# Context attention in a decoder layer: the query path runs two tiles ahead, the slot is cut into four equal segments, and the rounded keys come in two F32R parts instead of three BF16 parts

**Profiler page.** One profiled execution on the slowest core, in us unless ns is written; L12 is line 12 of the kernel. 1 busy time (PEld: TensorE's weight loads), 2 busy tenths in 40 slices (PEclk: granted clock), 3 DMA queues, 4 the chain that ended last, 5 costly groups with the idle time before them and its releaser, 6 DMA issues. The chain is left out here.

```text
span 3669.9 us, 61958 instructions
## 1 busy us (share of the span) xinstructions
PE 3289.4 (90%) x19461; PEld 2609.6 (71%) x19492; DVE 2174.6 (59%) x4623; ACT 1897.3 (52%) x4646; POOL 1613.5 (44%) x3076
## 2 busy tenths in 40 slices
PE   6799999999999999999897888799789999964992
PEld 3688888888888888888784444588667777762441
DVE  4577677776776767666634777555275575621223
ACT  3576776767767676676313555444354454530110
POOL 2677778777777777776400000255430000004103
PEclk8899999999999999999998999899999999976996
DMA  4122222222222222223531000233362112063325
GB/s 112 52 73 60 73 56 64 71 63 70 67 64 70 62 72 57 64 68 85 173 103 70 15 11 14 73 115 112 103 229 92 46 46 92 0 200 129 121 92 157
DMA packets 428042, 302.15 MB, mean 82 GB/s; under 512 B 130896, under 2 KB 348368, under 8 KB 426736
## 3 DMA queue, kind: packets, MB, share of 16 engines
q1 hardware_dynamic: 422768, 283.74, 26.2%
q0 software_dynamic: 5120, 16.78, 1.4%
HBM read 190.75 MB, written 109.71 MB: 82 GB/s over the span
## 5 line engine op out<-in xcount | busy, mean ns | idle before, releaser
L634 PE MATMUL gd_PJ<-xn_lead,gd_w_rest 128*128 128x512 f32 x1024 | 421.7, 412 | 0.0
L634 PE MATMUL gd_PJ<-xn_lead,gd_w_lead 128*128 128x512 f32 x1024 | 403.3, 394 | 0.0
L634 PE MATMUL gd_PJ<-xn_rest,gd_w_lead 128*128 128x512 f32 x1024 | 402.0, 393 | 0.0
L1076 POOL TENSOR_TENSOR gd_T<-gd_T,gd_prod 32x14 f32<-32x14 f32 (+6 forms) x896 | 317.1, 354 | 70.2
L1073 POOL TENSOR_TENSOR gd_prod<-gd_L,gd_T 32x14 f32<-32x14 f32 (+6 forms) x896 | 291.8, 326 | 70.2
L799 DVE SCALAR_TENSOR_TENSOR gd_conv<-gd_pre,gd_cur_a,gd_conv 128x512 f32<-128x512 f32 x384 | 296.1, 771 | 10.2 <-ACT gd_conv L957 3.4
L634 PEld LDWEIGHTS gd_PJ<-xn_lead,gd_w_lead 128*128 128x128 f32 x1024 | 193.7, 189 | 43.7
L634 PEld LDWEIGHTS gd_PJ<-xn_lead,gd_w_rest 128*128 128x128 f32 x1024 | 194.5, 190 | 37.7
L634 PEld LDWEIGHTS gd_PJ<-xn_rest,gd_w_lead 128*128 128x128 f32 x1024 | 194.7, 190 | 35.3
L2598 POOL MEMSET ms_rank<- 128x1 f32 x8 | 0.3, 99 | 485.1 <-POOLq L55 485.1
L1490 POOL TENSOR_TENSOR xt_xt<-x_xres,x_bpb 128x512 f32<-128x512 f32 x16 | 20.4, 1277 | 428.2 <-DVE xt_y L1706 304.4
(11 more groups left out here) (409 smaller groups left out, 9063.0 us busy)
## 6 DMA issues: line engine op xcount, KB each, us to landing
turned_queries_keys<-f_wq SPq DMA_DIRECT2D x16, 1280.0 KB, 6.0
x_wo<-decay_sums SPq DMA_DIRECT2D x64, 256.0 KB, 3.8
triangles<-gd_Lo SPq DMA_DIRECT2D x64, 256.0 KB, 3.5
gd_W<-turned_image SPq DMA_DIRECT2D x64, 256.0 KB, 2.9
gd_T<-inverse_image SPq DMA_DIRECT2D x64, 256.0 KB, 3.4
gated_outputs<-gd_og SPq DMA_DIRECT2D x64, 256.0 KB, 2.8
go_ogt<-gated_outputs SPq DMA_DIRECT2D x16, 1024.0 KB, 5.9
sa_qT<-turned_queries_keys SPq DMA_DIRECT2D x16, 1024.0 KB, 5.6
```

Of the source, the lines that this page charges most:

```text
L634: mm = pe.matmul(bank, w_parts[wp][:, j, k, :], rhs, start=(k == 0 and wp == 1), stop=(k == KT - 1 and wp + xp == 0))
L1076: nc.gpsimd.tensor_tensor(T16[:, rows, 0:j], T16[:, rows, 0:j], prod[:, rows, 0:j], ALU.subtract).then_inc(solving, 1)
```

**Old kernel.**

| what | value |
|---|---|
| time, median of 3 runs | 3675.05 us (3671.47 to 3675.52) |
| the profiled execution | 3671.75 us, span 3669.9 us |
| busy over the whole span | PE 90%, DVE 59%, ACT 52%, POOL 44% |
| mean granted TensorE clock | 0.955 of full speed |
| first and last instruction of the 16 output additions of this stage | 2020.2 us and 2315.0 us |
| a DMA read of 1024 KB, issue to landing (median of one group) | 5.6 us |

**Computes.**

```python
q = (x @ Wq + bq).reshape(1, B * N, H, hd)          # x: the layer-normed tokens; H = 16, hd = 32
kv = (cond @ Wkv + bkv).reshape(1, -1, 2, H, hd)    # 4 x 64 = 256 context positions
...
q = _fq_sym(q, axis=-1)       # round(q / s) * s, s = max|q| / 127 of each token and head
k = _fq_sym(k, axis=-1)
v = _fq_sym(v, axis=2)
attn = jnp.einsum('bhqd,bhkd->bhqk', q, k)
attn = jax.nn.softmax(attn.astype(jnp.float32), axis=-1)
attn = _fq_unsigned(attn, axis=-1)    # s = max / 255
...
```

**Modification.** The queries of a tile are multiplied one slot earlier (tile t + 2 in slot t) and its input is turned a slot earlier still (tile t + 3). Quantising is split: bias and absolute maximum (`biased`) stand in the middle of VectorE's slot, the rest (`quantise`) near its end. On TensorE the products with Wq and Wp are each cut into two halves, and scores, halves of products and transposes alternate in four similar segments; the last values product of a tile moves to the next slot. VectorE's maxima of group 1 of the next tile move to the end of the slot before. The copy of turned probabilities of group 1 goes from VectorE to ScalarE. The keys stand as two F32R parts, rounded and remainder, and the turned queries are F32R too, so each group takes four matmuls. Wq is loaded at the start of `cross_tiles` instead of in `delta_out`.

```diff
-            sp.wait_ge(turned, NG)
-            sp.dma_start(wq, X["Wq"].rearrange("(k p) n -> p k n", p=P)).then_inc(xw_in, 16)
...
-            for part in range(3):
-                nc.gpsimd.memset(kbd[:, part], 0.0).then_inc(zeroed, 1)
-            pool.wait_ge(zeroed, 3)
+            for part in range(2):
+                nc.gpsimd.memset(kbd[:, part].bitcast(F32), 0.0).then_inc(zeroed, 1)
+            pool.wait_ge(zeroed, 2)
             pool.wait_ge(kT_ready, 2)
-            for part in range(3):
-                if part > 0:
-                    pool.wait_ge(reduced, part * GH)
-                for j in range(GH):
-                    rows = slice(j * XD, (j + 1) * XD)
-                    nc.gpsimd.tensor_copy(kbd[rows, part, :, j * KEYS:(j + 1) * KEYS], kT[rows, :, :]).then_inc(part_ready, 1)
-                if part < 2:
-                    pool.wait_ge(part_ready, part * GH + GH)
-                    for j in range(GH):
-                        rows = slice(j * XD, (j + 1) * XD)
-                        nc.gpsimd.tensor_tensor(kT[rows, :, :], kT[rows, :, :], kbd[rows, part, :, j * KEYS:(j + 1) * KEYS],
-                                                ALU.subtract).then_inc(reduced, 1)
-            pool.wait_ge(part_ready, 3 * GH)
-            pool.wait_ge(xw_in, 64)
+            for j in range(GH):
+                rows = slice(j * XD, (j + 1) * XD)
+                nc.gpsimd.tensor_copy(kbd[rows, 0, :, j * KEYS:(j + 1) * KEYS], kT[rows, :, :]).then_inc(part_ready, 1)
+            pool.wait_ge(part_ready, GH)
+            for j in range(GH):
+                rows = slice(j * XD, (j + 1) * XD)
+                nc.gpsimd.tensor_tensor(kbd[rows, 1, :, j * KEYS:(j + 1) * KEYS], kT[rows, :, :],
+                                        kbd[rows, 0, :, j * KEYS:(j + 1) * KEYS].bitcast(F32), ALU.subtract).then_inc(part_ready, 1)
+            pool.wait_ge(part_ready, 2 * GH)
...
+        wq = sb("wq", [P, KT, DIM])
...
+        qT = sb("qT", [P, 2, GR, P], F32R)
...
-            slot(0, 0, 0, False, True)
-            with eng.Fori(0, TILES // 2 - 1) as i:
-                slot(i * 2 + 1, i, 1, True, True)
-                slot(i * 2 + 2, i + 1, 0, True, True)
-            slot(TILES - 1, TILES // 2 - 1, 1, True, False)
+            last = TILES - 1
+            slot(0, 0, 0, last)
+            with eng.Fori(0, (TILES - 4) // 2) as i:
+                slot(i * 2 + 1, i, 1, 3)
+                slot(i * 2 + 2, i + 1, 0, 3)
+            for t in range(TILES - 3, TILES):
+                slot(t, t // 2, t % 2, last - t)
...
+            sp.dma_start(wq[:, :, :], X["Wq"].rearrange("(k p) n -> p k n", p=P)).then_inc(wq_in, 16)
...
-            def queries(t):
-                pe.wait_ge(xT_ready, t + 1)
-                for k in range(KT):
+            def queries(t, ks):
+                if ks[0] == 0:
+                    pe.wait_ge(xT_ready, t + 1)
+                for k in ks:
                     mm = pe.matmul(psQ[:, :], xT[:, k, :], wq[:, k, :], start=(k == 0), stop=(k == KT - 1))
-                mm.then_inc(q_sum, 1)
+                if ks[-1] == KT - 1:
+                    mm.then_inc(q_sum, 1)
...
                 for half in range(2):
                     cols = slice(half * DIM, (half + 1) * DIM)
-                    for part in range(3):
+                    for part in (1, 0):
                         mm = pe.matmul(psS[g % 2][:, :, :].rearrange("p h n -> p (h n)")[:, cols], qT[:, par, g, :],
-                                       kbd[:, part, g, cols], start=(part == 0), stop=(part == 2))
+                                       kbd[:, part, g, cols], start=(part == 1), stop=(part == 0))
                 mm.then_inc(s_sum, 1)
...
-            def project(t):
-                pe.wait_ge(oT_ready, t + 1)
-                for g in range(GR):
+            def project(t, gs):
+                if gs[0] == 0:
+                    pe.wait_ge(oT_ready, t + 1)
+                for g in gs:
                     mm = pe.matmul(psQ[:, :], oT[:, g, :], wp[:, g, :], start=(g == 0), stop=(g == GR - 1))
-                mm.then_inc(y_sum, 1)
-
-            def slot(t, i, s, prev, nxt):
+                if gs[-1] == GR - 1:
+                    mm.then_inc(y_sum, 1)
+
+            lower, upper = range(0, KT // 2), range(KT // 2, KT)
+
+            def slot(t, i, s, left):
+                prev = not first(t)
                 pe.wait_ge(exp_done, t * GR + 1)
                 scores(t, s, 2)
                 if prev:
-                    pe.wait_ge(qT_ready, t + 1)
-                    turn_o(t - 1)
+                    values(t - 1, 3)
                 turn_p(t, 0)
-                if nxt:
+                if left > 1:
                     if prev:
-                        pe.wait_ge(oT_ready, t)
-                    turn_x(t + 1)
+                        pe.wait_ge(y_ready, t)
+                    queries(t + 2, lower)
+                if left > 0:
+                    turn_q(t + 1)
+
+                pe.wait_ge(exp_done, t * GR + 2)
+                scores(t, s, 3)
                 pe.wait_ge(o_ready, t + 1)
                 values(t, 0)
-                pe.wait_ge(exp_done, t * GR + 2)
-                scores(t, s, 3)
                 turn_p(t, 1)
-                if nxt:
-                    if prev:
+                if left > 1:
+                    queries(t + 2, upper)
+                if left > 0:
+                    pe.wait_ge(qT_ready, t + 2)
+                if prev:
+                    turn_o(t - 1)
+
+                if left > 0:
+                    pe.wait_ge(exp_done, t * GR + 3)
+                    scores(t + 1, 1 - s, 0)
+                if prev:
+                    if left > 1:
+                        pe.wait_ge(qf_ready, t + 3)
+                    else:
                         pe.wait_ge(y_ready, t)
-                    queries(t + 1)
+                    project(t - 1, lower)
                 values(t, 1)
                 turn_p(t, 2)
-                if prev:
-                    if nxt:
-                        pe.wait_ge(qf_ready, t + 2)
-                    project(t - 1)
-                if nxt:
-                    turn_q(t + 1)
-                values(t, 2)
-                if nxt:
-                    pe.wait_ge(qT_ready, t + 2)
-                    pe.wait_ge(exp_done, t * GR + 3)
-                    scores(t + 1, 1 - s, 0)
-                turn_p(t, 3)
-                if nxt:
+
+                if left > 0:
                     pe.wait_ge(exp_done, t * GR + 4)
                     scores(t + 1, 1 - s, 1)
-                values(t, 3)
+                if prev:
+                    project(t - 1, upper)
+                values(t, 2)
+                turn_p(t, 3)
+                if left > 2:
+                    turn_x(t + 3)
 
             pe.wait_ge(ident_in, 16)
             pe.wait_ge(ident_ready, 1)
             turn_x(0)
-            queries(0)
+            pe.wait_ge(wq_in, 16)
+            queries(0, range(KT))
+            turn_x(1)
+            pe.wait_ge(xT_ready, 2)
             turn_q(0)
+            pe.wait_ge(qf_ready, 1)
+            queries(1, range(KT))
             pe.wait_ge(qT_ready, 1)
+            turn_x(2)
             scores(0, 0, 0)
             scores(0, 0, 1)
             tiles(pe, slot)
+            values(TILES - 1, 3)
             turn_o(TILES - 1)
-            project(TILES - 1)
+            pe.wait_ge(y_ready, TILES)
+            project(TILES - 1, range(GR))
...
-            def slot(t, i, s, prev, nxt):
+            def slot(t, i, s, left):
+                prev = not first(t)
                 exps(t, s, 0)
+                if left > 1:
+                    copy_xT(t + 2)
+                if prev:
+                    copy_p(t - 1, 3)
                 exps(t, s, 1)
+                if left > 0:
+                    copy_qT(t + 1, 1 - s)
+                exps(t, s, 2)
                 if prev:
                     copy_oT(t - 1)
-                if nxt:
-                    copy_xT(t + 1)
-                exps(t, s, 2)
+                copy_p(t, 1)
                 exps(t, s, 3)
-                if nxt:
-                    copy_qT(t + 1, 1 - s)
-                copy_p(t, 3)
 
             copy_xT(0)
+            copy_xT(1)
             copy_qT(0, 0)
             tiles(act, slot)
+            copy_p(TILES - 1, 3)
             copy_oT(TILES - 1)
 
...
             def normalise(t):
+                if not first(t):
+                    dve.wait_ge(x_turned, t)
                 nc.vector.tensor_copy(st[:, 0:1], mean[:, bass.ds(t, 1)])
...
-            def quantise(t, par):
-
+            def biased(t):
                 dve.wait_ge(q_sum, t + 1)
                 nc.vector.tensor_tensor(qf[:].rearrange("p h d -> p (h d)"), psQ[:, :], bqb[:, :], ALU.add).then_inc(qf_ready, 1)
                 dve.wait_ge(qf_ready, t + 1)
                 nc.vector.tensor_reduce(am[:, :], qf[:], AX.X, ALU.max, apply_absolute_value=True).then_inc(am_ready, 1)
+
```

(119 more changed lines are left out.)

**After the run.** The kernel now needs 1.6% less time.

The changed kernel takes 3617.18 us (median of 4 runs, 3612.63 to 3619.06) against 3674.96 us before: a ratio of 0.9843, 95% interval 0.9826 to 0.986, 57.8 us less. The forecast was 3635 us, 40 us less, with 3616 to 3657 as its range, so the time lies near the lower end of it. The profiled execution of the changed kernel, the fastest of its four, has a span of 3610.8 us, before 3669.9 us.

A forecast was written before the change was run, and what follows sets the result against it. No engine saturated: a loop through TensorE, VectorE and ScalarE bounds the stage, with a quantising chain in it. Gain 45 - 8 (longer start) + 3 (lighter last slots) = 40 us, so 3635 us, range 3616 to 3657.

The forecast's parts named there:

- TensorE at about 15.0 us a tile: Context attention stage: TensorE's busy time was to fall from 16.6 to about 15.0 us a tile through shorter scores.
- VectorE at about 15.1: Context attention stage: moving one copy to ScalarE was to take 0.6 us a tile from VectorE, from 15.7 to about 15.1.
- TensorE's 1.6 us from the shorter scores alone: Scores on TensorE: four F32R matmuls for six BF16, 0.22 us apart, save about 0.4 us a group, 1.6 a tile.
- 1.5 to 2.5 us for waits: Steady tile: idle time expected to remain, from the query product's sum before the bias and Exp of group 3.
- 45 us from 15 tiles: Steady slots: a tile of about 17.3 us, 3.0 less than 20.29, over 15 slots gives 45 us.
- 8 us of longer start: Stage start: second query product, second quantising before the first maxima and late load of Wq cost 8 us.
- 3 us back from lighter last slots: Stage end: the lighter last two slots return 3 of the 8 us put on the longer start.
- way to the other side: Stage loop: orders lock, product halves precede awaited scores, tile stays 20.3 us, about 3682 us; slower by over 0.2%: 0.03.

**Why the prediction was right in direction and range, and low by a third.**

The kernel went from 3675.0 to 3617.2 us. The prediction said 3635 us, with 3616 to 3657 as range.

**The main cause is the new order of work in the context attention.** A slot is one pass of an engine's loop, and a tile's step is the time from one output addition to the next. In the kernel before, the scores of the next tile waited for a quantising chain of the same slot; VectorE waited 28.8 us for scores and TensorE 21.1 us for Exp in 200 us of the steady stretch. With the queries prepared two tiles ahead and the two products cut into halves, these waits are 4.8 and 5.0 us, and a tile takes 16.92 instead of 20.29 us. With the new order but the old three BF16 key parts a tile took 17.49 us and the kernel 3629.1 us (ratio 0.9874). So the order accounts for 2.8 of the 3.4 us a tile, and the two F32R parts for the last 0.6. From the other side it comes out alike: with the old order, the two F32R parts and the clock held at full by unused matmuls, a tile took 19.6 us, 2.7 more than in the changed kernel.

**Halving the products is needed for it.** With everything else of the change kept and the products issued whole, the kernel took 3677.4 us (ratio 1.0018) with tiles of about 21 us: scores stood behind a whole product, and VectorE waited 5.1 us for them. TensorE's clock fell as well in that run; its one steady tile at full clock took 19.6 us. So preparing the queries two tiles ahead gave nothing in the kernel's time without the halves, and 0.7 us a tile at most. No run has the halves without the two tiles ahead, so how much of the gain needs the greater distance stays open. Of the other parts, moving one copy of turned probabilities to ScalarE is worth about 10 us of the stage (with it back on VectorE the stage took 312.4 instead of 300.8 us and the kernel 3632.7 us, ratio 0.9896; 1.6 of the 11.6 us are a fall of the clock in the last product, and the medians are 15.5 us apart), and putting the quantising last is worth nothing (with it in the middle the kernel took 3620.5 us, the stage 300.9 us, and a steady tile even 16.73 instead of 16.92 us).

**The busy times came out, one of them partly by luck.** The prediction put TensorE at about 15.0 us a tile and VectorE at about 15.1; the trace after has 177.73 / 200 x 16.92 = 15.0 and 175.82 / 200 x 16.92 = 14.9 us. But it had TensorE's 1.6 us from the shorter scores alone, 0.4 us a group. A group went from 1.47 to 1.20 us, which is 0.27 us, or 1.1 us a tile: the F32R matmuls of a group start 0.23 to 0.33 us apart here, not 0.22. With the three BF16 parts in the new order TensorE was busy 185.01 / 200 x 17.49 = 16.2 us a tile, where the kernel before had 16.6; so the new order itself gave the other 0.4 to 0.5 us, which the prediction did not have. It then allowed 1.5 to 2.5 us for waits, for a tile of 17.3 us. The remaining idle time of VectorE is 2.0 us, and the tile 16.92 us: 0.4 us a tile better.

**The sum missed in its sizes.** It had 45 us from 15 tiles, 8 us of longer start and 3 us back from lighter last slots, in all 40 us. The stage in fact became 54.9 us shorter, made of these terms:

| term | forecast | measured |
|---|---|---|
| 14 steps from slot to slot | -45 (counted as 15) | 14 x (20.29 - 16.92) = -47.2 |
| two steps of 21.56 us and one of 20.47 instead of 20.29 us in the kernel before | none | -2.7 |
| the last three slots shorter than the steady 16.92 us (16.5, 12.5 and 11.4) | -3 | -10.4 |
| the last step, from the last slot to the last output addition (8.0 before, 8.1 after) | none | +0.1 |
| start, to the first output addition | +8 | +5.4 (the first Exp is 7.5 us later; the faster first slots give 2.1 back) |
| stage | -40 | -54.9 |

The measured terms add up to 54.8, the missing 0.1 being rounding. The largest miss is the 7.4 us of the last slots, since the last two have neither a query product nor a quantising; the forecast took these for a small item without adding them up. The size of the steps gives 2.2 us, the slower steps of the kernel before 2.7 and the start 2.6. The start was put down to the second query product and the late load of Wq: with the old order and the late load the first Exp came only 0.3 us later, so nearly all of the 7.5 us is left to the second product, which took 5.35 us at a lowered clock, and the second quantising. The remaining 4.2 us of the spans' difference of 59.1 lie outside the stage, where the traces of all kernels here differ by up to 11 us; the medians differ by 57.8 us. The time lies inside the range by 1.2 us, less than that spread, so that much is luck.

The prediction's way to the other side, a loop that locks so that halves of products stand before awaited scores, did not come about. Its time of about 3682 us doesn't follow from its own terms either: 3675 + 8 - 3 is 3680 us.

**The clock was left out of the argument.** The two slower steps of the kernel before are tiles in which TensorE's granted clock fell: it was 0.52 of full between 2087.0 and 2090.5 us, right behind a pause of 2.1 us. After the change TensorE never pauses more than 0.7 us at once in the steady slots and the clock is 1.00 throughout the steady stretch. The prediction treated 1.6 us of saved TensorE time a tile as a plain gain, and that step fails in the old order: with the shorter scores alone the kernel took 3668.7 us (ratio 0.9992, interval up to 1.0003). The pause was the same 2.1 us with less work around it, and now the clock fell to half for about 3.5 us in most tiles. With six unused matmuls in that pause the clock stayed at full, a tile took 19.6 us and the kernel 3654.2 us (ratio 0.995). So the shorter scores are worth 0.7 us a tile in the old order and 0.6 in the new one where the clock stays up, and close to nothing where it falls.

The Trainium skill, in "TensorE: Matmul & The Clock Gate", section "What's actually happening", describes the low clock as the default that activity releases, with 1.2 and 2.4 GHz as its two levels. By that description the traces agree: a stretch that lies wholly in a fall has 0.50 of full clock (as from 2254 to 2260 us with the quantising in the middle of VectorE's slot), one outside of any has 1.00, and the filled pause kept the upper level.

What stays open besides the distance of two tiles: why the copy's 0.6 us on VectorE lets the clock fall in some tiles and not in others. The steps of the run with that copy put back come in pairs, 18.8 and 18.6 and then twice 17.1 us; no run here varied it.

**What to carry to other kernels.**

When three engines are tied in a loop and none is saturated, look for the chain whose result is needed in the slot that makes it, and make it one tile earlier; and cut the long products so that no short piece that another engine awaits stands behind a whole one. Here the first without the second gained nothing in the kernel's time. Shortening work on the busiest engine gains little while that engine's pauses are set by others, and may gain nothing if TensorE's clock then falls behind a pause. Look at the granted clock in each tile, not only at the stage's mean, and compare the duration of the same matmuls behind the pause.

**What the runs showed of the hardware.**

- In the old order with the shorter scores TensorE paused 2.1 us before the scores of group 2 and the clock then fell to half for about 3.5 us in most tiles; the same four matmuls took 2.05 instead of 1.19 us. In the kernel before, with the same pause of 2.1 us and 0.27 us more work in each group's scores, it fell behind 2 of 15 such pauses. A pause of 1.54 us, with another of 0.67 us shortly before it, in the run with one copy put back on VectorE, was followed by a fall in about half of the tiles. The pauses of 0.7 us in the steady slots of the changed kernel were followed by none, nor were the pauses of up to 1.37 us in its last tiles.
- Two F32R parts of the keys take four matmuls of 512 columns a group where three BF16 parts take six, but not two thirds of the time: 1.20 us a group as against 1.47. In the stage before, F32R matmuls start 0.22 us apart; in a group of these scores (from 2103.07 us in the changed kernel) they start 0.23 to 0.33 us apart, the BF16 ones of the kernel before 0.22.
